# The static orders of four engines and the TensorE bank assignment of a four-layer graph-network kernel, replaced

**Profile.** How to read it: one execution, slowest core, us unless ns; L and a number is a source line. 1 busy time by engine, 2 the same in 40 slices (tenths; PEclk the granted TensorE clock), 3 DMA queues, 4 the chain that set the end, 5 groups by cost and what they waited for, 6 DMA issues and landing times.

```text
span 245.6 us, 5690 instructions; the slowest of 8 cores (242.2 to 245.6 us)
## 1 busy us (share of the span) xinstructions
PE 233.1 (95%) x1689; PEld 158.4 (64%) x1689; DVE 216.5 (88%) x734; ACT 202.5 (82%) x546; POOL 129.3 (53%) x149
## 2 busy tenths in 40 slices
PE   7997878999999999999999999999999999999993
PEld 2684346885879697797698685565465555645581
DVE  2368999999999999899997889799979899788995
ACT  4457999999999999999996786989869776966870
POOL 5139399578699888753736557262111502063063
PEclk9979999999999999999999999999999999999999
DMA  5885000000000000000000000000000000000014
GB/s 147 213 212 151 3 0 3 1 1 4 0 4 0 0 5 0 0 3 1 4 0 3 0 1 3 0 3 1 0 3 1 3 0 0 3 0 1 3 43 129
DMA packets 9951, 5.82 MB, mean 24 GB/s; under 512 B 321, under 2 KB 9793, under 8 KB 9922
## 3 DMA queue, kind: packets, MB, share of 16 engines
q1 hardware_dynamic: 7794, 4.42, 7.0%
q10 hardware_dynamic: 2128, 1.05, 1.4%
HBM read 4.42 MB, written 1.05 MB: 22 GB/s over the span
## 4 chain that ended last, share of the span: by engine, by line
PE 74%; DVE 11%; ACT 4%; SPq 3%; DMA 3%; issue 3%; DVEq 1%; POOL 0%; ACTq 0%
PE banks L512 14%; PE banks L514 14%; PE banks L513 14%; PE banks L657 12%; PE banks L646 5%; PE banks L765 3%; DMA xw<-in_x 3%; PE banks L752 3%; DVE logit L1329 2%; PE banks L625 2%; SPq L479 2%; PE banks L699 2%; PE banks L710 1%; DVE xw L1513 1%; DVE k_rows L1292 1%
## 5 line engine op out<-in xcount | busy, mean ns | idle before, releaser
L920 ACT ACTIVATE prob<-prob,negmax 128x128 f32<-128x128 f32 x128 | 49.5, 399 | 0.1
L1135 POOL TENSOR_TENSOR prob<-prob,rowinv 128x512 f32<-128x512 f32 x30 | 34.0, 1152 | 10.2 <-DVE rowinv L1353 10.0
L657 PE MATMUL banks<-u_t,probT 128*128 128x128 f32 x256 | 31.3, 277 | 0.0
L657 PEld LDWEIGHTS banks<-u_t,probT 128*128 128x128 f32 x256 | 30.1, 192 | 1.2 <-DVE probT L1359 0.2
L1329 DVE CUSTOM_DVE_ANT_0 logit<-banks,l_mask_t 128x128 f32<-128x128 f32 x128 | 28.0, 285 | 0.6 <-PE banks L625 0.6
L1183 POOL TENSOR_TENSOR hs_lo<-hs,hs_hi 128x512 f16<-128x512 f32 x10 | 12.5, 1253 | 29.9 <-DVE hs_hi L1507 12.0
L920 ACT ACTIVATION_READ_ACCUMULATOR prob<-prob,negmax 128x1 f32 x128 | 25.4, 198 | 0.0
L512 PE MATMUL banks<-agg_hi_t,wih_hi 128*128 128x512 f16 (+1 forms) x63 | 23.2, 369 | 0.4 <-DVE agg_lo_t L1446 0.4
L512 PE MATMUL banks<-hs_hi,whh_hi 128*128 128x512 f16 (+1 forms) x63 | 23.2, 369 | 0.1
L514 PE MATMUL banks<-agg_hi_t,wih_lo 128*128 128x512 f16 (+1 forms) x63 | 23.2, 369 | 0.0
L514 PE MATMUL banks<-hs_hi,whh_lo 128*128 128x512 f16 (+1 forms) x63 | 23.2, 369 | 0.0
(11 more groups left out here) (215 smaller groups left out, 675.8 us busy)
## 6 DMA issues: line engine op xcount, KB each, us to landing
xw<-in_x SPq DMA_DIRECT2D x4, 256.0 KB, 7.8
adj_in<-in_adj SPq DMA_DIRECT2D x4, 256.0 KB, 7.5
out<-xw ACTq DMA_DIRECT2D x3, 256.0 KB, 2.4
weight_sb<-in_weight SPq DMA_DIRECT2D x1, 589.5 KB, 8.0
fc_sb<-in_fc SPq DMA_DIRECT2D x2, 256.0 KB, 6.8
fc_sb<-in_fc SPq DMA_DIRECT2D x1, 512.0 KB, 8.4
gru_sb<-in_gru SPq DMA_DIRECT2D x1, 512.0 KB, 9.2
out<-xw ACTq DMA_DIRECT2D x2, 128.0 KB, 2.3
```

Of the source, the lines that this page charges most:

```text
L657: last = mm(bank_of(st)[:, 0:D], probT[:, b % RPT, cols(h)], u_t[:, b % RU, cols(h)], start=(h == 0), stop=(h == HEADS - 1))
L920: a.activation(prob[:, b % RP, cols(h)], prob[:, b % RP, cols(h)], ACT.Exp, scale=sign, bias=negmax[:, b % RP, h:h + 1], accum_out=rowsum[ ...
L1135: p.tensor_tensor(four(prob[:, b % RP, c]), four(prob[:, b % RP, c]), rowinv[:, b % RP, 4 * half:4 * half + 4].unsqueeze(2) .broadcast_to( ...
```

**Old kernel.**

| | before |
|---|---|
| time, median of 3 (lowest to highest) | 246.6 us (245.42 to 248.21) |
| the profiled execution, span of the slowest core | 245.6 us |
| spans of the 8 cores | 242.2 to 245.6 us |
| mean granted TensorE clock, the two dies | 0.996 and 0.993 |
| TensorE (PE) busy | 233.1 us, 95% |
| VectorE (DVE) busy | 216.5 us, 88% |
| ScalarE (ACT) busy | 202.5 us, 82% |
| GpSimd (POOL) busy | 129.3 us, 53% |
| chain that ended last | PE 74%, DVE 11%, ACT 4%, SPq 3%, DMA 3%, issue 3% |

**Computes.**

```python
h = relu(layernorm(x)); x = x + L0(h, adj, ...)   # 8-head attention
#   feat_proj = h @ fc_w + fc_b, per head; logits = q + k.T; leaky_relu; softmax
#   sigmoid((attn @ feat_proj) @ fp_w + fp_b + h)
h = relu(layernorm(x)); x = x + L1(h, adj, ...)   # 1-head attention, leaky 0.2, softmax
h = relu(layernorm(x)); x = x + L2(h, adj, ...)   # (h + adj @ h) -> relu(W1) -> W2
h = relu(layernorm(x)); x = x + L3(h, adj, ...)   # 5 steps of a gated recurrent unit:
#   m = h @ weight[l]; agg = A.T @ m; gi = agg @ w_ih.T + b_ih; gh = h @ w_hh.T + b_hh
#   r = sigmoid(i_r + h_r); z = sigmoid(i_z + h_z); n = tanh(i_n + r * h_n)
#   h = (1 - z) * n + z * h
```

**Modification.** Only the string `ORDER` differs: the sequence of the steps on each engine, the banks, and for some steps the engine. On GpSimd `DF` goes from 1 to 8 steps, `LO` from 7 to 10, `KB` from 6 to 8, `AL` from 1 to 3, `J` from 3 to 4, `NM` from 30 to 31, `ZD` from 5 to 4; all of these come from, or go to, VectorE. ScalarE takes 4 `HI` steps from VectorE. `PK:0` and `U:1,1` go from ScalarE to VectorE, and a few more `U` and `PT` steps change sides between the two. No instruction is added or left out beyond the form that a step has on its engine. The diff is cut: of the TensorE and ScalarE lists only the start is shown, of the other two all.

```diff
     "tensor": """
-        PH:0@0 PH:1@1 PH:2@0 PQ:0@2 HT:0,0@1 PB@0 PQ:1 PG:0@3 PG:1@4 KQ:0@2 PO@5 U:0@4,2 S:0@0,1 HT:0,1@3 PS@4 S:1@6,7 PW:0@2
-        PW:1@5 PW:2@0 U:1@1,6 U:2@7,1 S:2@6,7 S:3@2,3 KQ:1@4 ADJ:0@6 HT:0,2@7 U:3@2,3 PW:3@1 PT:0@6,4 KQ:2@7 S:4@5,6
...
+        PB@3 PH:0@4 PQ:0@7 HT:0,0@4 PH:1@1 PQ:1 PG:0@3 PG:1@0 KQ:0@6 U:0@2,3 PO@7 S:0@4,5 PS@0 HT:0,1@6 U:1@2,7 PW:0@3 S:1@4,5
+        S:2@1,2 ADJ:0@6 PW:1@7 PW:2@0 KQ:1@4 U:2@5,1 S:3@2,3 PH:2@7 U:3@2,3 HT:0,2@7 PT:0@5,4 KQ:2@7 PW:3@6 S:4@4,5 O:0@1
...
     """,
     "scalar": """
-        PX PF PK:0 LA:0,0 PQ HT:0,0 PG:0 PG:1 PB KQ:0 PL:0 LA:0,1 PO U:0,0 U:0,1 PL:1 HT:0,1 LA:0,2 LK:0 PW:0 PW:1
-        U:1,0 U:1,1 PS PW:2 U:2,0 E:0 E:1 KQ:1 HT:0,2 E:2 PW:3 LK:3 KQ:2 E:3 U:3,0 PT:2,0 PT:2,1 E:4 LK:5 PW:4 E:5
...
+        PX PF LA:0,0 PB HT:0,0 PQ PG:0 PG:1 KQ:0 LA:0,1 U:0,1 PL:0 PO U:0,0 PS HT:0,1 U:1,0 LK:0 PW:0 E:0 PW:1 LA:0,2 PW:2
+        U:2,0 KQ:1 E:1 HT:0,2 E:2 LK:3 PW:3 E:3 U:3,0 KQ:2 U:3,1 PT:2,0 PT:2,1 E:4 LK:5 PW:4 E:5 X1:0 LK:6 PT:4,1 PT:4,0 U:4,1
+        U:4,0 LA:0,3 PT:5,0 PT:5,1 E:6 HT:0,3 HT:1,0 E:7 E:8 PL:1 PT:6,0 V1:0 E1:0 KQ:3 LK:9 PT1:0 U:8,0 LK:10 PT:7,1 E:9 E:10
...
+    """,
+    "vector": """
+        LN:0,0 PK:1 PK:0 HT:0,0 PQ AM:0 LN:0,1 PG:0 PG:1 KQ:0 LN:0,2 S:0 HT:0,1 SM:0 PS U:1,1 S:1 S:2 PW:0 SM:1 LK:1 PW:1 SM:2
+        E:0 S:3 LN:0,3 LK:2 KQ:1 PE HT:0,2 E:1 PT:0,0 ADJ:0 PT:0,1 E:2 U:2,1 SM:3 PW:2 S:4 PW:3 O:0 PT:1,0 PT:1,1 SM:4 LK:4
+        KQ:2 O:1 E:3 S:5 S:6 SM:5 E:4 PT:3,0 PT:3,1 ADJ:1 ADJ:2 O:2 PW:4 O:3 ADJ:3 E:5 SM:6 X1:0 LN:1,0 S:7 U:5,1 U:5,0 S:8
+        SM:7 U:6,0 LK:7 LK:8 E:6 HT:1,0 HT:0,3 U:7,1 O:4 SM:8 O:5 U:6,1 U:7,0 E:7 S:9 D1:0 PT:6,1 E:8 S:10 KQ:3 U:8,1 PT:7,0
+        E1:0 PT:8,0 SM:9 AL:1 PT:8,1 SM:10 O1:0 O:6 S:11 LN:2,0 O:7 E:9 SM:11 U:9,0 U:10,0 U:9,1 O:8 E:10 S:12 PT:9,1 SM:12
+        PT:9,0 U:11,0 X1:1 PT:10,0 E:11 PT:10,1 S:13 LN:1,1 O:9 PT:11,0 O:10 U:11,1 PT:11,1 E:12 SM:13 Z:0 O:11 S:14 X1:2 E:13
+        LN:1,2 HT:1,1 U:14,0 NM:12,0 AE:0 Y:0 LN:3,0 D1:1 S:15 LA:3,0 O:12 SM:14 HT:1,2 N:0 U:15,0 SM:15 U:15,1 I:0 PR E1:1
+        O:13 O1:1 E:14 LN:2,1 AG:0 D1:2 E:15 GH:0 PT:14,0 GM:0 GI:0 AE:1 PT:14,1 Z:1 E1:2 ZD:0 HW:0 O:14 O1:2 LN:2,2 O:15 AE:2
+        X1:3 LN:1,3 AG:1 Y:1 LA:1,3 LN:3,1 GM:1 HT:1,3 Z:2 GI:1 AE:3 D1:3 ZD:1 HW:1 N:1 I:1 E1:3 AG:2 O1:3 LN:2,3 Y:2 LN:3,2
+        AG:3 GM:2 GI:2 LA:3,2 Z:3 ZD:2 HW:2 N:2 GM:3 GI:3 Y:3 LN:3,3 ZD:3 AG:4 AG:5 LA:3,3 HW:3 GM:4 GI:4 N:3 GM:5 LO:3 GI:5
+        AG:6 ZD:4 DF:5 ZD:5 HW:5 HI:5 GM:6 GI:6 AG:7 HW:4 DF:6 ZD:6 HW:6 HI:6 AG:8 GM:7 GI:7 GM:8 GI:8 AG:9 ZD:8 ZD:7 HW:8
+        AG:10 GM:9 LO:8 GI:9 DF:9 ZD:9 GM:10 AG:11 GI:10 LO:7 GM:11 GI:11 AG:12 DF:11 ZD:11 AG:13 GM:12 GI:12 DF:12 ZD:12
+        HW:12 HW:10 LO:12 AG:14 GM:13 GI:13 HI:10 GM:14 GI:14 AG:15 DF:13 DF:14 ZD:13 ZD:14 GM:15 AG:16 GI:15 LO:14 HW:13
+        DF:15 ZD:15 GM:16 GI:16 HI:15 AG:17 DF:16 ZD:16 HW:16 XT:0 LO:16 GM:17 AG:18 GI:17 DF:17 GM:18 GI:18 AG:19 AG:20 DF:18
+        GM:19 GI:19 GM:20 GI:20 HW:18 DF:19 DF:20 ZD:19 XT:1 XT:2 XT:3 XT:4
     """,
     "gpsimd": """
-        PC LN:0,0 LN:0,1 LN:0,2 XB:0 XB:1 LN:0,3 PL:0 PL:1 AM:1 NM:0,0 NM:0,1 KB:1,0 KB:1,1 NM:1,0 NM:1,1 NM:2,0
-        NM:2,1 NM:3,0 NM:3,1 KB:2,0 AM:2 NM:4,0 NM:4,1 KB:2,1 NM:5,0 NM:5,1 LN:1,0 LA:1,0 NM:6,0 NM:6,1 XB:2 AM:3
-        NM:7,0 NM:7,1 AL:1 NM:8,0 NM:8,1 KB:3,0 KB:3,1 XL:0 NM:9,0 NM:9,1 NM:10,0 NM:10,1 LN:2,0 XB:3 NM:11,0 NM:11,1
-        LN:1,1 LA:1,1 NM:12,1 NM:13,0 NM:13,1 LN:1,2 LA:1,2 LN:3,0 J:0 PL:2 LN:2,1 NM:14,0 NM:14,1 NM:15,1 XL:1 LO:0
-        LN:2,2 LN:1,3 LN:3,1 LA:3,1 DF:1 LO:1 XL:2 LN:2,3 LN:3,2 XL:3 LO:2 J:2 LN:3,3 J:3 LO:5 LO:6 HW:8 LO:7 ZD:9
-        HW:11 ZD:13 HW:13 HW:14 HW:15 LO:15 ZD:17 HW:17 ZD:18 ZD:20 HW:19 HW:20
-    """,
-    "vector": """
-        LN:0,0 AL:0 AM:0 PK:1 LN:0,1 HT:0,0 PQ LN:0,2 PG:0 PG:1 KQ:0 KB:0,0 KB:0,1 S:0 S:1 PE PW:0 LN:0,3 SM:0 SM:1 PS
-        LK:1 HT:0,1 S:2 S:3 E:0 SM:2 SM:3 LK:2 U:2,1 ADJ:0 KQ:1 E:1 HT:0,2 PW:1 PT:0,0 PW:2 PT:0,1 E:2 PW:3 S:4 O:0
-        PT:1,0 PT:1,1 SM:4 LK:4 E:3 S:5 O:1 KQ:2 PT:3,0 SM:5 S:6 U:3,1 SM:6 E:4 PT:3,1 PW:4 ADJ:1 O:2 O:3 ADJ:2 ADJ:3
-        E:5 X1:0 U:4,1 U:5,0 LN:1,0 S:7 U:5,1 S:8 AE:0 LK:7 SM:7 E:6 SM:8 LK:8 HT:1,0 U:6,0 U:7,0 U:7,1 HT:0,3 O:4 E:7
-        O:5 D1:0 PT:6,1 S:9 S:10 O:6 KQ:3 E:8 E1:0 SM:9 SM:10 U:8,0 U:8,1 S:11 O1:0 O:7 U:9,0 E:9 U:9,1 AL:2 PT:8,0
-        PT:8,1 LN:2,0 SM:11 E:10 S:12 O:8 PT:9,0 U:10,0 PT:9,1 SM:12 PT:10,0 PT:10,1 X1:1 E:11 O:9 S:13 O:10 U:11,0
-        LN:1,1 SM:13 U:11,1 PT:11,0 PT:11,1 Z:0 E:12 S:14 O:11 NM:12,0 AE:1 AE:2 E:13 X1:2 LN:1,2 HT:1,1 Y:0 U:14,0
-        D1:1 LN:3,0 S:15 LA:3,0 AE:3 SM:14 SM:15 PR HT:1,2 N:0 I:0 E1:1 AL:3 O1:1 O:12 LN:2,1 E:14 AG:0 D1:2 O:13 GH:0
-        U:15,0 GM:0 E:15 NM:15,0 GI:0 PT:14,0 PT:14,1 PT:15,0 E1:2 Z:1 DF:0 ZD:0 HW:0 O1:2 O:14 LN:2,2 O:15 X1:3
-        LN:1,3 Y:1 AG:1 LA:1,3 LN:3,1 GM:1 HT:1,3 GI:1 Z:2 D1:3 N:1 ZD:1 E1:3 HW:1 I:1 HI:1 J:1 AG:2 O1:3 LN:2,3 Y:2
-        LN:3,2 GM:2 AG:3 GI:2 DF:2 Z:3 ZD:2 LA:3,2 HW:2 GM:3 GI:3 N:2 Y:3 LN:3,3 DF:3 AG:4 AG:5 ZD:3 LA:3,3 GM:4 HW:3
-        N:3 GI:4 GM:5 LO:3 GI:5 AG:6 DF:4 DF:5 ZD:4 ZD:5 HW:4 HW:5 HI:5 GM:6 GI:6 AG:7 LO:4 DF:6 ZD:6 HW:6 HI:6 AG:8
-        GM:7 GM:8 GI:7 GI:8 DF:7 DF:8 AG:9 ZD:7 ZD:8 HW:7 AG:10 GM:9 GI:9 LO:8 DF:9 GM:10 GI:10 HW:9 HI:9 AG:11 DF:10
-        LO:9 ZD:10 HW:10 HI:10 GM:11 GI:11 LO:10 AG:12 DF:11 ZD:11 AG:13 GM:12 GI:12 LO:11 DF:12 ZD:12 HW:12 HI:12
-        LO:12 GM:13 AG:14 GI:13 DF:13 GM:14 AG:15 GI:14 AG:16 DF:14 ZD:14 GM:15 GI:15 LO:14 DF:15 ZD:15 GM:16 HI:15
-        GI:16 AG:17 DF:16 ZD:16 HW:16 HI:16 LO:16 GM:17 AG:18 GI:17 XT:0 DF:17 AG:19 GM:18 GI:18 AG:20 DF:18 GM:19
-        GM:20 GI:19 GI:20 HW:18 DF:19 DF:20 ZD:19 XT:1 XT:2 XT:3 XT:4
+        PC LN:0,0 AL:0 LN:0,1 KB:0,0 KB:0,1 LN:0,2 AM:1 XB:0 XB:1 NM:0,0 NM:0,1 LN:0,3 KB:1,0 KB:1,1 NM:1,0 NM:2,0 NM:1,1
+        NM:2,1 KB:2,0 NM:3,0 NM:3,1 KB:2,1 NM:4,1 NM:4,0 PL:0 AM:2 NM:5,0 NM:5,1 LN:1,0 LA:1,0 NM:6,0 NM:6,1 AL:2 NM:7,0
+        NM:7,1 NM:8,0 PL:1 NM:8,1 KB:3,0 AM:3 KB:3,1 XL:0 XB:2 NM:9,0 NM:9,1 NM:10,0 NM:10,1 LN:2,0 NM:11,0 NM:11,1 LN:1,1
+        LA:1,1 XB:3 NM:12,1 NM:13,0 NM:13,1 LN:1,2 LA:1,2 LN:3,0 PL:2 J:0 NM:14,0 NM:14,1 LN:2,1 NM:15,0 NM:15,1 AL:3 DF:0
+        LO:0 XL:1 LN:2,2 LN:1,3 LN:3,1 LA:3,1 DF:1 J:1 LO:1 XL:2 LN:2,3 LN:3,2 DF:2 XL:3 LO:2 J:2 DF:3 LN:3,3 J:3 DF:4 LO:5
+        LO:6 LO:4 DF:7 DF:8 HW:7 HW:9 LO:9 DF:10 ZD:10 HW:11 LO:11 LO:10 HW:14 HW:15 LO:15 ZD:17 HW:17 ZD:18 ZD:20 HW:19 HW:20
     """,
```

More of the change, by code:

```diff
@@ L111 @@
     "tensor": """
-        PH:0@0 PH:1@1 PH:2@0 PQ:0@2 HT:0,0@1 PB@0 PQ:1 PG:0@3 PG:1@4 KQ:0@2 PO@5 U:0@4,2 S:0@0,1 HT:0,1@3 PS@4 S:1@6,7 PW:0@2
-        PW:1@5 PW:2@0 U:1@1,6 U:2@7,1 S:2@6,7 S:3@2,3 KQ:1@4 ADJ:0@6 HT:0,2@7 U:3@2,3 PW:3@1 PT:0@6,4 KQ:2@7 S:4@5,6
-        O:0@0 PT:1@1,4 S:5@5,6 PT:2@0,1 O:1@4 PW:4@2 S:6@0,1 PT:3@5,4 ADJ:1@6 ADJ:2@7 O:2@5 ADJ:3@0 O:3@1 U:4@4,1
-        U:5@5,0 S:7@6,7 PT:4@2,4 PT:5@5,1 U:6@3,2 S:8@4,5 U:7@6,2 HT:0,3@7 HT:1,0@0 O:4@1 O:5@4 V1:0@0 D1:0@3 PT:6@2,0
-        S:9@4,5 S:10@6,7 KQ:3@3 U:8@1,0 O:6@2 PT:7@4,5 S:11@6,7 PT1:0@2 O:7@4 O1:0@5 U:9@2,3 PT:8@6,5 S:12@0,1
@@ L117 @@
[L117 to L126, removed]
@@ L127 @@
-        GU:14@3 GH:15@6 GR:15@4 GU:15@2 GI:15@3 GR:16@6 GI:16@7 T:17@3 GH:16@6 GH:17@2 AG:17@4 XT:0@3 GU:16@6 GU:17@7
-        T:18@6 GR:17@4 AG:18@5 GI:17@6 T:19@4 GH:18@0 GR:18@2 AG:19@1 GU:18@7 GI:18@6 AG:20@1 GH:19@0 GR:19@7 GR:20@6
-        GH:20@1 GI:19@7 GI:20@2 GU:19@6 GU:20@3 XT:1@2 PH:3@7 XT:2@3 XT:3@2 XT:4@7
+        PB@3 PH:0@4 PQ:0@7 HT:0,0@4 PH:1@1 PQ:1 PG:0@3 PG:1@0 KQ:0@6 U:0@2,3 PO@7 S:0@4,5 PS@0 HT:0,1@6 U:1@2,7 PW:0@3 S:1@4,5
+        S:2@1,2 ADJ:0@6 PW:1@7 PW:2@0 KQ:1@4 U:2@5,1 S:3@2,3 PH:2@7 U:3@2,3 HT:0,2@7 PT:0@5,4 KQ:2@7 PW:3@6 S:4@4,5 O:0@1
@@ new lines @@
+        PT:1@0,5 PT:2@4,1 O:1@0 S:5@2,3 PW:4@6 S:6@0,1 O:2@7 ADJ:1@4 PT:3@5,2 ADJ:2@1 ADJ:3@0 O:3@3 PT:4@2,7 U:4@3,6 S:7@4,5
+        U:5@0,1 PT:5@6,2 S:8@3,4 U:6@5,7 HT:0,3@6 U:7@1,2 HT:1,0@4 O:4@3 O:5@5 D1:0@6 S:9@2,3 V1:0@0 U:8@4,7 PT:6@5,1 S:10@2,3
+        KQ:3@6 O:6@1 PT1:0@5 PT:7@0,3 PT:8@2,7 S:11@4,5 O1:0@6 U:9@3,0 O:7@2 U:10@1,7 O:8@5 S:12@1,2 PT:9@6,3 U:11@0,5
+        S:13@1,2 PT:10@7,3 O:9@6 O:10@7 PT:11@3,4 Z:0@2 U:12@1,6 O:11@0 S:14@4,5 HT:1,1@3 U:13@2,0 H:0@7,5 U:14@4,7 Y:0@5
+        V1:1@0 D1:1@3 PT:12@4,1 PT:13@7,0 S:15@2,3 HT:1,2@5 O:12@4 PT1:1@6 U:15@3,7 HT3:0@2 O:13@5 O1:1@6 AG:0@2 V1:2@0 GH:0@3
@@ new lines @@
+        D1:2@4 GR:0@7 GI:0@2 PT:14@6,1 GU:0@5 PT:15@7,6 Z:1@4 PT1:2@3 O:14@0 O1:2@3 H:1@7,2 O:15@1 T:1@7 Y:1@3 AG:1@1 GH:1@5
+        GR:1@7 Z:2@1 HT:1,3@0 GI:1@3 GU:1@5 D1:3@2 H:2@0,6 V1:3@2 HT3:1@0 Y:2@6 PT1:3@5 AG:2@1 O1:3@0 GR:2@4 T:3@2 GH:2@5
+        GI:2@1 AG:3@0 GU:2@6 GR:3@5 Z:3@0 GH:3@6 GU:3@7 H:3@3,2 HT3:2@0 GI:3@4 Y:3@1 T:4@6 GH:4@3 GH:5@0 AG:4@2 AG:5@6 GR:4@5
+        GI:4@2 GR:5@7 HT3:3@1 GU:4@5 AG:6@6 GI:5@2 T:7@3 GU:5@7 GR:6@0 GU:6@2 GH:6@3 AG:7@5 GI:6@1 GH:7@6 T:8@0 GH:8@3 GU:7@5
@@ new lines @@
```

(22 more changed lines are left out.)

**Effect.** The kernel now needs 2.0% more time.

| | before | after |
|---|---|---|
| time, median of 4 (lowest to highest) | 246.56 us (245.42 to 248.21) | 251.86 us (251.06 to 252.48) |
| ratio, 95% interval | | 1.0196 (1.0148 to 1.0243) |
| spans of the 8 cores | 242.2 to 245.6 us | 246.6 to 250.4 us |
| PE, DVE, ACT, POOL busy, us | 233.1, 216.5, 202.5, 129.3 | 233.4, 213.4, 204.6, 146.1 |

A forecast was written before the change was run, and what follows sets the result against it. TensorE's matrix work was taken to bound the kernel where it is full, VectorE's work from 20 to 40 us. 246.6 - 1.3 (front) - 1.0 (recurrent stalls) = 244.3 us, 8 times in 10 between 239.5 and 249.5.

The forecast's parts named there:

- No order makes that work shorter: TensorE at 60 to 80 and 180 to 200 us: busy 20 of 20 us at full clock, so its matrix work bounds the kernel.
- 1 us of gain: Recurrent part: a new order may close or open small hidden stalls of TensorE; 1 us gained in the likeliest case.
- The key block moved to GpSimd saves 0.6 us: Stretch from 20 to 40 us: latency to the first scores falls by 2.64 - 2.08 = 0.6 us.
- VectorE is rid of 2.64 us: Ahead of its score work, VectorE loses the first group's key block, two halves taking 2.64 us; part comes back.
- one eviction coming over to VectorE: Front: one eviction comes from ScalarE, an estimated 0.7 us, giving back part of VectorE's 2.64 us.
- What is gained in front is kept to the end: 0.6 to 2 us gained before TensorE is saturated stays, as the work behind is in TensorE's order.
- Seven differences moved to GpSimd are worth nothing: Recurrent part: 0.66 us each on VectorE, about 1.18 on GpSimd; frees 4.6 us of VectorE, not the limit; no gain.
- in the worst case 8 us: Recurrent part: 8 differences on GpSimd arrive late for their group's next matmuls, losing 8 us; less 1.3 in front, 253 us.

**Why the prediction was wrong.**

**The cause.** The new order takes 5.3 us more (246.6 to 251.9 us), and all of it arises in the first 130 us, in two ways. The larger is the order itself: cores that kept full clock took 247.3 us on average against 243.1 us for such cores of the old kernel, 4.2 us more. On a pair of cores compared by the matrix work that TensorE still has before it, the distance is 3.6 us: 1.7 us are there at 60 us, though the two were level at 30 us, and 1.9 us come up from 60 to 130 us. There the first network's softmax runs on ScalarE, VectorE, GpSimd and TensorE at once, three of them nearly full, and the new lists make TensorE wait for splits, probabilities and banks where the old ones did not. The smaller differs from core to core, and is made of two things. In the traced execution 7 of 8 cores fell to 1.2 GHz for 3.4 us at about 39 us, after ten microseconds in which TensorE was busy for 6.6 us against 8.0 us in the old kernel; over equal work this cost about 1 us. And on two of the eight, the slowest among them, a small VectorE instruction beside GpSimd's divisions took 2.76 us, which over equal work costs 2.0 us, with a fall or without. Over all executions cores with a lower mean clock took 249.2 us, 1.9 us more than the kernel's others; a part of that is a later start. The old kernel has a fall too, at 11 to 13 us; such cores took 0.9 us more (244.0 against 243.1 us).

**That the order is the cause was shown from both sides.** An equal piece of matrix work, from 175 to 105 us before the end of TensorE's list, took 71.1 us on each of the 8 cores with the old order and 73.0 us on each of the 8 with the new one. Lists joined from the old front (first 47 us) and the new rest took 255.4 us, and from the new front and the old rest 253.7 us. Both were slowed where the two parts meet, but their traces have the loss of the middle only where the middle is new: the same piece took 73.3 us on every core with the old front and the new middle, and 71.1 us on every core with the new front and the old middle. And at 45 us the old front is 0.1 us behind the old kernel, the new one 2 us. No single step was found to make the loss. With one division moved back to VectorE the wait for it went from 1.0 to 0.3 us, and a wait of 0.6 us for ScalarE took its place.

**That the clock and the long instruction are causes** rests on cores with the same order in four traces. From about 33 to 62 us, over equal work, 12 cores with neither took 28.5 to 28.6 us, 10 with a fall 29.3 to 29.8 us, 2 with the long instruction alone 30.5 us, and 8 with both 30.5 to 31.7 us. One edit removed both: with the second group's splits put earlier on VectorE no core fell in 5 executions, none had the long instruction in the traced one, and the ratio to the old kernel was 1.0157 (1.0143 to 1.0171) instead of 1.0196 (1.0148 to 1.0243), although the order's own loss had grown by 0.6 us over that piece. The two intervals overlap, so the gain in time is likely and not proven, and it can't be divided between the two; that the falls stopped is shown. Why one core falls and its neighbour with the same lists does not stays open: with that edit TensorE was busy for 6.87 us of the ten from 30 to 40 us and kept its clock, and with the old recurrent order put back, which changes nothing before 161 us, a core was busy for 6.58 us of them and kept it too. The Trainium skill says on "TensorE: Matmul & The Clock Gate", Part 1, that throttled is the default state and activity releases it; the traces agree as far as the clock rose only after warm-up matmuls, at 10 to 12 us where they came late and at 4 to 7 us where they came first.

**Point by point.**

- *"No order makes that work shorter", as TensorE is busy for 20 of 20 us from 60 to 80 us.* This step failed. The work is the same (233.1 and 233.4 us busy), but a full engine in the old order says nothing of how full another order keeps it. The forecast knew that order may open stalls, and gave them 1 us of gain; it was 4.2 us of loss with the clock kept, and it arose not in the recurrent part, where the forecast looked for it, but before 130 us. From 180 to 200 us, in the recurrent part, TensorE was full in both.
- *The key block moved to GpSimd saves 0.6 us, and VectorE is rid of 2.64 us.* Mis-sized: 2.64 us is what the slowest core showed, where GpSimd worked beside it. On four other cores the two halves took 1.36 us, so the 2.03 us on GpSimd are 0.7 us longer there. The forecast also counted one eviction coming over to VectorE where the lists have two, `PK:0` and `U:1,1`. The first scores started at 19.1 to 21.3 us in the old kernel and at 20.7 to 22.5 us in the new one, also because TensorE's first step, the small bias product, waited until 4.7 to 5.7 us and held up the warm-up behind it. How much of the delay is due to which was not separated.
- *What is gained in front is kept to the end.* There was nothing to keep: level at 30 us, 1.7 to 3.4 us behind at 60 us. A loss is kept in the same way: the 3.6 and 5.5 us of distance at 130 us arrive at the end.
- *The late start of TensorE* was not in the forecast. With the warm-up put first again the kernel took 252.8 us, ratio 1.0185, no better; but there the clock fell at 10 to 13 us on every core, so what the late start alone costs stays open.
- *Seven differences moved to GpSimd are worth nothing, and in the worst case 8 us.* The first was right. They took 1.38 us each, not 1.18, and the recurrent stretch took 78.8 us against 79.0 us. With the recurrent order put back from 161 us on, and five of the seven differences with it, the kernel took 253.5 us and gained nothing.
- *The clock* was not in the forecast at all, though the profile page of the old kernel had it in its row of granted clock: 7 in the third slice. *The wait of VectorE beside GpSimd* was there for the recurrent part alone, and came in the first network's softmax.

**What to carry to other kernels.**

A busy share of 100% in the profile bounds the order that was profiled, not a new one. Where four engines are all nearly full, moving one step moves the wait, so compare how much of the limiting engine's list is left at each time, and find the stretch that falls behind before guessing at its cause. Read a duration on every core before building a sum on it, and give TensorE's clock a term of its own where the order decides how idle TensorE gets: here a fall in the middle cost a core about 1 us. Compare cores over equal work before the difference of two spans is put down to the clock.
